# Q, K and V projections with one load ring, ScalarE copying K, and a new order of the first two groups

**Trace summary.** One profiled execution on the slowest core, in us unless ns is written; L12 is line 12 of the kernel. 1 busy time (PEld: TensorE's weight loads), 2 busy tenths in 40 slices (PEclk: granted clock), 3 DMA queues, 4 the chain that ended last, 5 costly groups with the idle time before them and its releaser, 6 DMA issues. The chain is left out here.

```text
span 3528.0 us, 53039 instructions; the slowest of 8 cores (3506.5 to 3528.0 us)
## 1 busy us (share of the span) xinstructions
PE 2864.4 (81%) x14312; PEld 1178.1 (33%) x14456; DVE 2195.6 (62%) x3335; ACT 2291.8 (65%) x2698; POOL 613.8 (17%) x827
## 2 busy tenths in 40 slices
PE   0266999999988973877779999999999973699998
PEld 0043444444433431333322222222222232434443
DVE  4778998999987933222224444444444434999894
ACT  1788766776774611222259999999999913776672
POOL 0012443443442200000000000000000000344320
PEclk9989999999998986999899999999999986999999
DMA  5700112111111025121221111112111061011011
GB/s 169 232 25 30 44 37 67 43 38 65 43 39 52 25 79 180 59 77 60 72 57 23 45 23 40 28 23 45 23 27 41 1 226 49 19 55 43 31 49 60
DMA packets 81437, 206.68 MB, mean 59 GB/s; under 512 B 11385, under 2 KB 23801, under 8 KB 79100
## 3 DMA queue, kind: packets, MB, share of 16 engines
q1 hardware_dynamic: 81148, 203.29, 19.1%
HBM read 157.10 MB, written 46.14 MB: 58 GB/s over the span
## 5 line engine op out<-in xcount | busy, mean ns | idle before, releaser
L1315 ACT ACTIVATE p3et<-p3sc 128x1230 bf16<-128x1230 f32 (+3 forms) x720 | 802.6, 1185 | 54.4 <-PE p3av L1283 46.2
L1283 PE MATMUL p3av<-p3et,p3vx 128*128 128x410 bf16 (+1 forms) x2560 | 601.7, 342 | 0.4 <-ACT p3et L1315 0.4
L1264 PE MATMUL p3sc<-p3qd,p3kd 64*128 64x410 bf16 (+1 forms) x2560 | 433.5, 337 | 89.8 <-ACT p3et L1315 57.1
L627 PE MATMUL f1psA<-T,f1big 128*128 128x512 fp8e4 x2048 | 490.4, 381 | 8.6 <-ACT f1big L826 6.8
L1244 DVE TENSOR_TENSOR p3sc<-p3sc,p3strip 128x410 f32<-128x410 f32 (+17 forms) x432 | 202.0, 467 | 322.5 <-PE p3sc L1264 321.8
L817 ACT ACTIVATE f1cv<-f1H,cbsb,cwsb 128x512 f32<-128x512 f32 x256 | 207.7, 811 | 251.8 <-DVE f1H L521 244.2
L1222 DVE RECIPROCAL p3rr<-p3av 64x410 f32<-64x410 f32 (+1 forms) x80 | 217.5, 2719 | 224.2 <-PE p3av L1283 224.2
L876 POOL COPY f1small<-f1H 128x2 f32<-128x2 f32 x224 | 232.2, 1037 | 634.7 <-DVE f1H L521 432.4
L1283 PEld LDWEIGHTS p3av<-p3et,p3vx 128*128 128x128 bf16 x2560 | 179.6, 98 | 345.3 <-issue 284.7
L627 PEld LDWEIGHTS f1psA<-T,f1big 128*128 128x128 f16 x2048 | 191.8, 98 | 258.5 <-issue 47.0
L653 PE MATMUL f1psM<-f1big,T 128*128 128x512 bf16 x981 | 238.8, 381 | 11.8 <-DVE f1H L521 9.0
(11 more groups left out here) (163 smaller groups left out, 4250.2 us busy)
## 6 DMA issues: line engine op xcount, KB each, us to landing
f1big<-w SPq DMA_DIRECT2D x64, 512.0 KB, 6.0
f1big<-x SPq DMA_DIRECT2D x64, 256.0 KB, 3.8
x1s<-f1big SPq DMA_DIRECT2D x64, 256.0 KB, 2.8
p2x<-x1s SPq DMA_DIRECT2D x32, 512.0 KB, 3.9
p3kd<-kscr SPq DMA_DIRECT2D x32, 512.0 KB, 7.2
f1xin<-x SPq DMA_DIRECT2D x31, 512.0 KB
p3qd<-qscr SPq DMA_DIRECT2D x32, 256.1 KB, 7.8
kscr<-p2kst SPq DMA_DIRECT2D x64, 128.0 KB, 1.9
```

Of the source, the lines that this page charges most:

```text
L627: ins = tensor.matmul(ps, yq[:, 512 * c + 128 * k:512 * c + 128 * (k + 1)], T2[:, 1024 * c + 512 * h:1024 * c + 512 * (h + 1)], start=Fals ...
L1264: ins = tensor.matmul(sc[n % 2][:, 512 * i:512 * i + qw], kd[s][p:p + 64, 128 * kt:128 * (kt + 1)], qd[s][p:p + 64, q0:q0 + qw], start=Tru ...
L1283: ins = tensor.matmul(av[b % 2][:, 0:qw], vx[h % 2][:, 128 * kt:128 * (kt + 1)], et[n % 3][:, QW * i:QW * i + qw], start=(t == 0 and i == ...
L1315: scalar.activation(dst[:, :, 0:qw], src[:, :, 0:qw], AF.Exp).then_inc(expd.h, expd.up())
```

**Old kernel.**

| | before |
|---|---|
| time, median of three | 3523.97 us |
| profiled execution: its time; the span of its slowest core | 3529.57 us; 3528.0 us |
| spans of the 8 cores in it | 3506.5 to 3528.0 us |
| TensorE, share of the span | 2864.4 us (81%) |
| ScalarE | 2291.8 us (65%) |
| VectorE | 2195.6 us (62%) |
| GpSimd | 613.8 us (17%) |
| DMA moved | 206.68 MB, mean 59 GB/s |
| TensorE granted clock, share of full: 1326 to 1388 us; 1440 to 1501 us | 0.56; 0.94 |

**Task.**

```python
x = x + 0.5 * ffn(layernorm(x), w1, conv_w, conv_b, w2)     # x: [4, 4096, 1024]
x = x + attn(layernorm(x), Wq, Wk, Wv, Wo, rel_bias_table)  # 16 heads of 64
x = x + 0.5 * ffn(layernorm(x), w1, conv_w, conv_b, w2)

def attn(h):
    q, k, v = heads(h @ Wq), heads(h @ Wk), heads(h @ Wv)   # the stage that is changed
    p = softmax(q @ k.T + bias)
    return (p @ v) @ Wo
```

**Modification.** Loads of x and of the three weights go through one ring of five buffers, in one fixed order, with V's and Q's weights loaded after the first x tiles; the weights of V are cast by ScalarE between copies of K, those of K and Q by VectorE. K is copied out of PSUM by ScalarE in place of VectorE. K and Q share four staging buffers. The first two groups are computed as K0 K1 V0 V1 Q0 Q1, the others as K V Q as before. The statistics of a tile have four sets of small columns in place of one, and VectorE makes them for four tiles in a row. The transposes of the next group's tiles stand after every second block of K (group 1 in K0, group 2 in Q1, then group g+1 in Kg). The number of matmuls and their shapes are unchanged. The diff, cut to its core (of the parts of TensorE and ScalarE, only lines that are there after the change):

```diff
-        wtmp = [ph.sb(f"wld{i}", [128, D], F32) for i in range(2)]
-        xin = [ph.sb(f"x{i}", [128, D], F32) for i in range(2)]
+        ring = [ph.sb(f"in{i}", [128, D], F32) for i in range(NR)]
...
-        kst = [ph.sb(f"kst{i}", [128, 512], BF16) for i in range(2)]
-        qst = [ph.sb(f"qst{i}", [128, 512], BF16) for i in range(2)]
-        sm = ph.sb("small", [128, 32], F32)
-        bn6, mv, rs, nb = sm[:, 0:12], sm[:, 12:14], sm[:, 14:15], sm[:, 15:16]
-        wld, xld, ksv, qsv = (ph.sems("wld", 2), ph.sems("xld", 2), ph.sems("ksv", 2),
-                              ph.sems("qsv", 2))
-        vs, wcast, bnd, rsd, nbd = (ph.sem("vs"), ph.sem("wcast"), ph.sem("bnd"),
-                                    ph.sem("rsd"), ph.sem("nbd"))
-        ps_, ud, ltd, utd = (ph.sem("ps"), ph.sem("ud"), ph.sem("ltd"),
-                                    ph.sem("utd"))
+        st = [ph.sb(f"st{i}", [128, 512], BF16) for i in range(4)]
...
+        order = []
+        for i in range(4):
+            order += [("x", i), ("k", 2 * i), ("k", 2 * i + 1)]
+        order += [("x", 4 + i) for i in range(4)]
+        order += [(kind, k) for kind in "vq" for k in range(ND)]
+        order += [("x", i) for i in range(8, NT)]
+        seq_of = {o: s for s, o in enumerate(order)}
+
+        blocks = [("k", 0), ("k", 1), ("v", 0), ("v", 1), ("q", 0), ("q", 1)]
+        for g in range(2, NG):
+            blocks += [("k", g), ("v", g)] + ([("q", g)] if qcols(g) else [])
+
+        turns = {("k", 0): 1, ("q", 1): 2}
+        turns.update({("k", g): g + 1 for g in range(2, NG - 1)})
...
-                def load_x(i):
-                    if i >= 2:
-                        sync.wait_ge(ud.h, ud.at(i - 1))
-                    sync.dma_start(out=xin[i % 2][:, :],
-                                   in_=self.x1s[128 * i:128 * (i + 1), :]
-                                   ).then_inc(xld[i % 2].h, xld[i % 2].up(16))
-
-                def load_w(k):
-                    if k >= 2:
-                        sync.wait_ge(wcast.h, wcast.at(k - 1))
-                    wd = (self.wkd, self.wvd, self.wqd)[k // ND]
-                    fc = k % ND
-                    sync.dma_start(out=wtmp[k % 2][:, :], in_=wd[128 * fc:128 * (fc + 1), :]
-                                   ).then_inc(wld[k % 2].h, wld[k % 2].up(16))
-
-                for i in range(4):
-                    load_x(i)
-                    load_w(2 * i)
-                    load_w(2 * i + 1)
-                for k in range(8, 24):
-                    load_w(k)
-                for g in range(NG):
+                def load(o):
+                    buf, ld, turn = slot(o)
+                    if turn > 1:
+                        kind, k = order[seq_of[o] - NR]
+                        free = {"x": ud, "k": kcast, "v": vcast, "q": qcast}[kind]
+                        sync.wait_ge(free.h, free.at(k + 1))
+                    kind, k = o
+                    src = {"x": self.x1s, "k": self.wkd, "v": self.wvd, "q": self.wqd}[kind]
+                    sync.dma_start(out=buf[:, :], in_=src[128 * k:128 * (k + 1), :]
+                                   ).then_inc(ld.h, ld.up(16))
...
+                for o in order[:16]:
+                    load(o)
+                for kind, g in blocks:
+                    if kind == "v":
+                        if g == 0:
+                            for k in range(ND):
+                                load(("q", k))
+                        elif g == 1:
+                            for i in range(8, 12):
+                                load(("x", i))
+                        continue
                     for db in range(ND):
-                        if g + 1 < NG and db % 2 == 0:
-                            load_x(4 * (g + 1) + db // 2)
-                        n = g * ND + db
-                        sync.wait_ge(kcp.h, kcp.at(n + 1))
-                        sync.dma_start(out=self.kscr[128 * db:128 * (db + 1),
-                                                     512 * g:512 * (g + 1)],
-                                       in_=kst[n % 2][:, :]
-                                       ).then_inc(ksv[n % 2].h, ksv[n % 2].up(16))
-                    if qcols(g):
-                        for db in range(ND):
-                            n, c = g * ND + db, qcols(g)
-                            sync.wait_ge(qcp.h, qcp.at(n + 1))
-                            with nc.allow_non_contiguous_dma(reason="one column"):
-                                sync.dma_start(out=self.qscr[128 * db:128 * (db + 1),
-                                                             512 * g:512 * g + c],
-                                               in_=qst[n % 2][:, 0:c]
-                                               ).then_inc(qsv[n % 2].h, qsv[n % 2].up(16))
-                for s in ksv + qsv:
+                        (store_k if kind == "k" else store_q)(g, db)
+                        if db % 2 == 0:
+                            continue
+                        i = None
+                        if kind == "k" and g < 2:
+                            load(("v", 4 * g + db // 2))
+                        elif (kind, g) == ("q", 1):
+                            i = 12 + db // 2
+                        elif kind == "k":
+                            i = 4 * (g + 2) + db // 2
+                        if i is not None and i < NT:
+                            load(("x", i))
...
+                for i in range(4, 8):
+                    stats(i)
+                    shift(i)
+                for k in range(ND):
+                    cast("q", k)
+                for kind, g in blocks:
+                    if kind == "q":
                         for db in range(ND):
-                            n, c = g * ND + db, qcols(g)
-                            vector.wait_ge(qmm.h, qmm.at(n + 1))
-                            if n >= 2:
-                                vector.wait_ge(qsv[n % 2].h, qsv[n % 2].at(16 * (n // 2)))
-                            vector.tensor_copy(qst[n % 2][:, 0:c],
-                                               psQ[:, 512 * (n % 2):512 * (n % 2) + c]
-                                               ).then_inc(qcp.h, qcp.up())
+                            copy_q(g, db)
+                            if g == 0 and db % 2:
+                                stats(8 + db // 2)
+                                shift(8 + db // 2)
+                    elif kind == "k" and (kind, g) in turns and g:
+                        for j in range(4):
+                            stats(4 * (g + 1) + j)
+                            shift(4 * (g + 1) + j)
...
 
                 for i in range(4):
                     turn(i)
+                for kind, g in blocks:
+                    if kind == "k":
+                        tensor.wait_ge(utd.h, utd.at(4 * (g + 1)))
+                    if g == 0:
+                        done = {"k": kcast, "v": vcast, "q": qcast}[kind]
+                        tensor.wait_ge(done.h, done.at(ND))
+                    if kind == "v":
+                        for j in range(4):
+                            i = 4 * g + j
+                            for h in range(2):
+                                n = 2 * i + h
+                                if n >= 2:
+                                    tensor.wait_ge(vcp.h, vcp.at(n - 1))
+                                for f in range(ND):
+                                    ins = tensor.matmul(
+                                        psV[:, 512 * h:512 * (h + 1)],
+                                        uT[g % 2][:, f, 128 * j:128 * (j + 1)],
+                                        w[1][:, D * f + 512 * h:D * f + 512 * (h + 1)],
+                                        start=(f == 0), stop=(f == ND - 1))
+                                ins.then_inc(vmm.h, vmm.up())
+                        continue
                     for db in range(ND):
                         n = g * ND + db
+                        if kind == "k":
+                            ps, wt, c, cp, mm = psK, w[0], 512, kcp, kmm
+                        else:
+                            ps, wt, c, cp, mm = psQ, w[2], qcols(g), qcp, qmm
                         if n >= 2:
+                            tensor.wait_ge(cp.h, cp.at(n - 1))
                         for f in range(ND):
                             ins = tensor.matmul(
+                                ps[:, 512 * (n % 2):512 * (n % 2) + c],
+                                wt[:, D * f + 128 * db:D * f + 128 * (db + 1)],
+                                uT[g % 2][:, f, 0:c], start=(f == 0), stop=(f == ND - 1))
+                        ins.then_inc(mm.h, mm.up())
+                        if db % 2 and (kind, g) in turns:
+                            turn(4 * turns[(kind, g)] + db // 2)
...
+                def copy_k(g, db):
+                    n, t = g * ND + db, staged("k", g, db)
+                    scalar.wait_ge(kmm.h, kmm.at(n + 1))
+                    if t >= 4:
```

(182 more changed lines are left out.)

**Estimate beforehand.** TensorE was taken to set the pace, losing time to waits in K. 38 us saved in the first group and 84 in the next six make 122 us, giving 3402 us, range 3384 to 3426.

**Effect.** Run time went down by 3.6%.

The kernel takes 0.9642 of its time before (95% interval 0.9627 to 0.9658): 126 us of 3524.03 us fall away, its executions 3396.66 to 3400.61 us. In some executions, of nearly every kernel here, the cores of one or both dies show a lower granted clock and the time is longer; the ratios and the ranges of times leave these out, the median of all six runs after (3425.77 us) does not, and the one profile of the kernel with only the x loads moved was such an execution (3738.2 us at a granted clock of 0.81), so that only its waits are used, not its durations.

The account below looks back on a forecast made before the run.

Parts of the forecast that it names:

- What bounds the stage: Whole stage: TensorE sets the pace but often idles; a group needs about 44.5 us, the second took 61.2, lost within K.
- The late x load, and x a group ahead: Within K: copies wait some 4 us each behind a statistic awaiting x; the ring, a group ahead, takes this away.
- The sum for the later groups: Six groups after the first: each loses about 14 us, 15 where Q is full, less in the last; 84 us.
- the 2 us allowed at the head of each K: Head of each later K: 2 us of wait, as four statistics start only after Q's last copy.
- The start: First group, K0 starting near 1345 as before: 94.2 us become 56 (42 plus ramp and waits), so 38 us fall away.
- the wait before V0: Before V0 in the first group: 5 us allowed for the last weights to arrive.
- New costs: ScalarE, per two blocks of K: norm, transposed copy, two K copies, 3.5 us against TensorE's 4.0; fits except in K0.
- The 3 us allowed in K0 for casts of V's weights: K0: casts of V's weights are added to ScalarE's work, so it does not fit there; 3 us allowed.
- The way to a slower time: Seven groups: ScalarE, TensorE, load queue lock; two K blocks take 10 us, not 7; about 3570 us; chance slower 0.02.

**Why the prediction was right, and where the gain came from.**

**Main cause.** The gain is 126 us of 3524, and some 98 us of it came from one thing: in the kernel before, the load of each x tile was issued only when VectorE was about to take its statistic, and the copies of K stood behind that statistic in VectorE's list. With the kernel before changed in nothing but loading x one tile earlier, its ratio was 0.9721. The second cause is the stop at the start, where the copies of K0 (K of the first group) stood behind all casts of V's and Q's weights, and TensorE waited 37.22 us. With this stop taken away too, and none of the change's buffers and moves, the kernel before took 0.9679, 113 of the 126 us. So the stop was worth some 15 us more, less than its length: in that kernel V0 and Q0 wait 2.0 and 4.6 us for weights, and K0 3.8 us for a copy; what else it pays is not shown. The last 13 us need the rest of the change.

**The predicted time.** 3402 us were forecast within 3384 to 3426, and 0.9642 of 3524.03 is 3398 us. Faster was forecast and came, by 126 us where 122 were reckoned.

**What bounds the stage: right.** The forecast took TensorE as the engine that sets the pace and a stall in K as the loss. After the change the 64 matmuls of K1 run in 13.97 us without a stop, as V and Q did before, and no wait for a copy of K is left, of 101.5 us before.

A page of the Trainium skill bears on this: "Perfetto Trace Analysis", section "Tensor Engine Instruction (MATMUL, LD_WEIGHTS)", says that ScalarE, VectorE and GpSimd take their instructions strictly first in, first out. The trace of the kernel before agrees: VectorE idled 4.20 us, to 1444.97, for the x load of the statistic ahead, though two K blocks were done at about 1443.4; it made the statistic, and only then copied K, at 1446.60.

**The late x load, and x a group ahead: right.** VectorE's waits for x fell from 139.1 to 19.4 us, 16.3 of them for the first tile (14.2 before). The load itself is no faster, 3.7 to 4.4 us to land in group 2 after the change against 3.5 to 4.0 in the group looked at before; it is only issued earlier. The Trainium skill, "DMA: Bandwidth & Descriptors", section "Anatomy of one DMA — SWDGE (gpsimd) path", fits one DMA on GpSimd's path as about 2.0 us and bytes over 436 GB/s, for these 512 KB an estimate of 3.2 us; the loads here go by SyncE, and what landed in 3.5 to 4.4 us is somewhat above it.

**Which part of the change did it: not separated by the forecast.** It credited the ring, with x there a group ahead, together with statistics that no longer stand before the copies of K. The runs separate them. Moving K's copies to ScalarE alone made the kernel slower by 37 us (ratio 1.0105), as they then stood behind a norm that waits for the same load; loading x earlier alone made it faster by 98 us. The new order of the first two groups and ScalarE's casts of V's weights, undone together, left the time as it was (0.9632 against 0.9642). Two staging buffers in place of four cost some 8 us, by ratios whose intervals overlap. Five load buffers against two were not tried by themselves.

**The sum for the later groups: somewhat low.** About 14 us were put on each of six groups, 84 in all. Groups 2 to 6 lost 18.4, 14.3, 16.9, 15.1 and 13.3 us, 15.6 on the mean: the 2 us allowed at the head of each K came in full in K3 and K4 alone, and group 2, without that wait, took 43.3 us where 44.5 were reckoned. The forecast named the waits and not what followed them: after a wait of 4.08 us in K1 before, 8 matmuls took 2.75 us, at a granted clock of 0.66 (1447.4 to 1450.2 us), where 16 at full clock took 3.62. TensorE's busy time over the whole kernel fell by 26.6 us (2864.4 to 2837.8) for the same matmuls, 24.8 of them in this stage (331.2 to 306.4), where its idle time fell by 101.2 (161.0 to 59.8). So about a fifth of the gain is faster matmuls. The sum holds it, as it went by the time of whole groups; the mechanism as forecast does not.

**The start: 38 us forecast for its first group.** Groups 0 and 1 together lost 48.9 us, where 38 and 14 make 52. The term that was off is the wait before V0: 5 us allowed, 9.48 us measured. The loads of V's weights stand in SyncE's list between stores of K, one for two blocks, so the last is issued at 1377.62 us, 2.2 us after K1's end, and cast from 1383.68 us on.

**New costs: right in the main.** ScalarE's 3.5 us for each two blocks (a norm, a transposed copy, two copies of K) fit into TensorE's 4.0 as forecast; a copy of K takes 583 ns. The 3 us allowed in K0 for casts of V's weights did not come as waits among its blocks: from K0 to K1 it took 20.0 us (1341.47 to 1361.42), as the first 16 matmuls took 6.30 us in place of 3.62, at a granted clock of 0.55 (1341.5 to 1347.6 us), and K1 waited 1.51 us for the last copy into `uT`. The 2 us at the head of later K's, where the first statistic comes late, came in K3 and K4 (1.97 and 1.98), 0.67 us in K5, none in K6, which follows V and not Q.

**The way to a slower time,** as forecast, was that norms, copies of K and loads lock together, at 10 us for two blocks of K. It did not happen with x a group ahead; it did with K's copies moved to ScalarE alone, at 10.4 us for two blocks.

Not settled: which part of the change brought the last 13 us, between the kernel with the two waits taken away and the changed one. Their profiled spans, 3408.2 and 3396.8 us, differ by 2.8 us ahead of the first block of K, by 2.6 in the first two groups and by 6.1 in the later ones. Before the change, with the two waits taken away, the rows show short waits for copies of K (8.9 us), for copies of Q (4.4 us) and for weights (6.6 us, against 9.5 us after the change). With K copied by VectorE again, and the statistics among the copies, the changed kernel lost some 21 us, but to statistics that come late for the transposes, so the run does not say what ScalarE's copies are worth by themselves.

**What to carry to other kernels.**

Where an engine idles for a DMA ahead of a small operation, look at what stands behind that operation in its list, and at where the issuing queue has the load: one tile earlier, with the same two buffers, was worth 98 us here. Moving the waiting work to another engine did not help here, because that engine's list held the same wait. A change of many parts is worth taking apart: two of its parts, a new order and two more staging buffers, carried little.

**What the runs showed of the hardware that was not expected.**

A short wait can cost more than its length. At the head of K3 TensorE waited 1.97 us, after 13.7 us of matmuls at full clock, and the 16 matmuls that followed took 5.12 us in place of 3.62. The stretches of the kernel after (us, busy time and number of instructions of each engine, granted clock, DMA share, GB/s):

```profile
1491.30:1494.80 3.50, 3.50 (x17) 1.46 (x15) 2.09 (x4) 0.00 (x0) 0.67 (x2) 1.00 0.21 75
...
1496.90:1500.00 3.10, 3.10 (x14) 1.48 (x15) 1.67 (x4) 2.79 (x4) 0.85 (x3) 0.54 0.46 116
1500.00:1502.90 2.90, 2.90 (x19) 1.50 (x18) 1.67 (x4) 0.77 (x3) 0.72 (x2) 0.91 0.52 189
1502.90:1506.30 3.40, 3.40 (x20) 1.57 (x17) 0.21 (x1) 3.00 (x4) 0.79 (x2) 1.00 0.41 112
```

The granted clock fell from 1.00 (2.4 GHz) to 0.54, near the lower level of 1.2 GHz, and was back at 1.00 some 6 us later, with matmuls running. It does not always fall: in the kernel with the old order a wait of 1.98 us at the head of K1 was followed by 16 matmuls in 3.62 us. The Trainium skill, "TensorE: Matmul & The Clock Gate", section "What's actually happening", says that "the default state is throttled, and activity releases the throttle"; these rows agree, as the clock rose again while matmuls ran.

Loads of 512 KB came much closer together in the changed kernel, with five buffers, than with two: Q's eight weight tiles were cast from 1384.93 to 1394.17 us after the change, 1.3 us apart, and 2.5 to 3.6 us apart before. From 1385 to 1390 us the core's DMA moved 401 GB/s. That lay beside V0 and V1; with two load buffers and the casts behind K0, Q0 waited 4.6 us for these weights.
